# Softmax maxima subtracted by TensorE instead of VectorE, in a fused cross-attention and expert block on one core

## The chip, the cores and the metric

The kernel runs on 1 core of one Trainium2 chip. The metric is the time of one execution on the device in microseconds (us). A core has five engines with instruction streams of their own: TensorE (PE in the profile; its weight loads are PEld), VectorE (DVE), ScalarE (ACT), GpSimd (POOL) and SyncE (SP, which here issues transfers). They meet only at semaphores: an instruction may wait until a semaphore has reached a count, and counts one up when it is done.

## The reference

The input x has 2 x 1024 tokens of width 256. The block is a gated cross-attention onto 77 context tokens per batch, with 16 heads of 16, and then a gated mixture of 8 experts of which each token uses 2:

```
q = layernorm(x) @ q_w.T + q_b      # 16 heads of 16
k, v = context @ k_w.T + k_b, context @ v_w.T + v_b
scores = q.k / sqrt(16), masked keys -> -inf
probs = softmax(scores)             # exp(scores - max) / sum
x = x + tanh(g_xattn) * (probs @ v)
gate = softmax(layernorm(x) @ gate_w); the best 2 of 8, renormalised
x = x + tanh(g_ffn) * sum over the 2 of weight * gelu(h @ w1[e]) @ w2[e]
```

The change touches only the subtraction of the maximum inside the softmax.

## The kernel before, in words

The 2048 tokens are 16 tiles of 128 (NT = 16), one token per partition. The first part of the program is a software pipeline of 24 steps (`attention_steps`): in step s each engine works on several tiles at once, each at another stage. Tile s is normalised and turned, and its queries are made; tile s - 1 gets its scores; tile s - 2 its maximum and exponential; tile s - 3 its probabilities turned and multiplied with the values, the residual and the statistics of the second layernorm; tile s - 4 is normalised again; tile s - 5 gets its gate logits. Between these, VectorE does the routing of a group of 4 tiles in small operations that are drawn one at a time by `route()` (two steps of four have many: 9 and 10, 13 and 14, and so on), and ScalarE, VectorE and GpSimd split half an expert's weights per step into two float16 parts (L674 and L732 on ScalarE, L1358 on VectorE, L604 on GpSimd). The second part is the experts: 16 pairs of blocks of tokens and 7 single ones, a fixed number, each turned (L954), multiplied up (L983), put through gelu and multiplied down (L1001). Weights come in over SyncE's queue while the first steps run.

What sets the order is the text of the program: each engine has a function `step` that lists its work of a step, and each engine runs its list strictly in order. For one tile the stages of the softmax are these. TensorE writes the scores of 16 heads x 77 keys to `pS`, four banks of 308 columns (L927 puts in the mask, with one row of inputs per bank, on partitions 0, 32, 64 and 96; L933 adds the products). VectorE takes the maximum of each head (L1268) and subtracts it in two halves of two banks (L1276, called twice, with the copy L1284 of the queries' input between them), from PSUM to `prob` in SBUF. ScalarE takes the exponential in place (L713). In the next step TensorE turns the probabilities (L823, in three batches), ScalarE copies them out (L666, L668), TensorE multiplies them with the values (L832), and VectorE divides by the sum: the reciprocal L1307, then L1310, the residual L1317, the statistics L1323 and L1328.

In TensorE's list of a step come: two batches of L823, the turning for the gate (L852), the third batch of L823, the turning of tile s (L868), 16 values matmuls, 4 gate matmuls (L887), 4 values matmuls, the queries (L898), in routing steps the ranks (L910, L913), and the scores. The turnings L852 and L868 and the queries `pQ` share one PSUM bank, `pT`; ScalarE copies out L852's result in L686, L868's in L695, the queries in L721. VectorE makes the low part of the queries in L1338. `pS` is free for the next tile's scores when both halves are subtracted (`shift_done`).

## Time and profile before

| | |
|---|---|
| median of 3 runs | 415.59 us (413.56 to 416.4) |
| the profiled execution: its time | 412.41 us |
| its span | 410.4 us |
| TensorE, weight loads, VectorE busy | 85%, 76%, 65% of the span |
| ScalarE, GpSimd busy | 47%, 44% |
| mean granted clock of TensorE | 0.888 |

The shares of busy time are means over two parts that differ. Up to about 182 us the pipeline of tiles runs, and all engines have work; from there on TensorE works on the experts and the others serve it. In the slices of the page TensorE is at 9 tenths in every slice of the second part, and VectorE, ScalarE and GpSimd fall from 8 or 9 tenths to 4, 3 and 2. The chain of work that ended last is by 69% TensorE, of which L983 and L1001 of the expert part make 25% and 24%.

### The profile page before, as it was taken

What the parts mean: (1) busy time and instruction counts of PE and PEld (TensorE: products, weight loads), DVE (VectorE), ACT (ScalarE), POOL (GpSimd) and SP (SyncE); (2) the same over time, 40 slices, a digit from 0 to 9 for tenths busy, and PEclk for the clock granted to TensorE, in tenths of its full rate; (3) what the DMA queues carried; (4) which work ended last, traced back from release to release, by engine and by line L of the source; (5) the groups of instructions that cost most, each with busy time, mean ns of one, the idle gap of its engine ahead of it and who ended that gap; (6) DMA issues with size and microseconds to landing.
All of it is one profiled execution on the core that took longest, in us unless ns stands there. A gap on an engine that the chain in (4) does not pass through costs nothing.

```text
span 410.4 us, 10136 instructions
## 1 busy us (share of the span) xinstructions
PE 350.4 (85%) x3458; PEld 311.8 (76%) x3458; DVE 268.4 (65%) x689; ACT 194.9 (47%) x363; POOL 182.5 (44%) x258
## 2 busy tenths in 40 slices
PE   2748799978978895529999999999999999999990
PEld 1537687767767695427999889999999998999980
DVE  1689688888987989589654444444455556667730
ACT  2359988869786793023333233333333333323320
POOL 7436635474884787836022333333333322253331
PEclk9969886689686886558999999999999999999996
DMA  6999993000110121246233333333322222243212
GB/s 203 330 369 341 329 322 127 15 13 15 67 67 14 41 80 65 81 120 213 55 54 54 54 54 54 54 54 54 54 44 45 46 27 33 35 69 58 28 24 26
DMA packets 31143, 38.83 MB, mean 95 GB/s; under 512 B 3435, under 2 KB 27960, under 8 KB 31096
## 3 DMA queue, kind: packets, MB, share of 16 engines
q1 hardware_dynamic: 22856, 28.38, 21.6%
q0 software_dynamic: 7248, 9.72, 13.6%
q8 instruction: 31, 0.51, 0.5%
q10 hardware_dynamic: 992, 0.09, 0.2%
q14 instruction: 16, 0.13, 0.1%
HBM read 25.28 MB, written 12.90 MB: 93 GB/s over the span
## 4 chain that ended last, share of the span: by engine, by line
PE 69%; DVE 11%; ACT 6%; issue 5%; DMA 4%; POOL 2%; SPq 1%; POOLq 0%; DVEq 0%; ACTq 0%
PE pS L983 25%; PE pP L1001 24%; PE pO L832 5%; PE pP L823 4%; PE pT L898 2%; ACT W L732 2%; DMA prob<-in_v_b 2%; POOL token_rows L536 2%; DVE mx L1268 1%; PE pS L933 1%; PE pT L868 1%; PE pO L954 1%; DVE prob L1276 1%; PE pT L954 1%; DMA out<-rows,blk_tok 1%
## 5 line engine op out<-in xcount | busy, mean ns | idle before, releaser
L619 POOL DMA_INDIRECT out<-rows,blk_tok x39 | 62.5, 1602 | 148.9 <-ACT rows L757 127.4
L1001 PE MATMUL pP<-W 128*128 x936 | 105.8, 273 | 0.0
L1001 PEld LDWEIGHTS pP<-W 128*128 128x128 f16 x936 | 91.3, 98 | 10.4
L983 PE MATMUL pS<-probT,W 128*128 128x256 f16 x768 | 88.0, 275 | 0.1
L1513 DVE CAST W<-prob 128x512 f16<-128x512 f32 x78 | 33.7, 432 | 80.5 <-PE pP L1001 73.8
L983 PEld LDWEIGHTS pS<-probT,W 128*128 x768 | 75.8, 99 | 9.8 <-issue 0.5
L746 ACT ACTIVATE prob<-pS 128x512 f32<-128x512 f32 x78 | 46.6, 597 | 53.4 <-PE pS L983 53.4
L757 ACT ACTIVATE rows<-pP,blk_w 128x256 f32<-128x256 f32 x39 | 16.8, 472 | 88.6 <-PE pP L1001 88.6
L1515 DVE TENSOR_TENSOR W<-prob,W 128x512 f16<-128x512 f32 x78 | 54.1, 694 | 2.7
L604 POOL TENSOR_TENSOR W<-W 128x256 f16<-128x256 f32 x72 | 51.3, 741 | 7.5 <-ACT W L732 7.5
L832 PE MATMUL pO<-vbd,probT 128*128 128x51 f32 (+1 forms) x320 | 45.4, 296 | 0.0
L832 PEld LDWEIGHTS pO<-vbd,probT 128*128 128x128 f32 (+1 forms) x320 | 43.9, 216 | 0.2
L536 POOL DMA_INDIRECT token_rows<-rows,sloti x32 | 34.1, 1064 | 9.2 <-issue 8.7
L823 PE MATMUL pP<-ident,prob 128*128 128x128 f32 (+1 forms) x160 | 33.2, 356 | 5.3 <-ACT probT L666 4.0
L823 PEld LDWEIGHTS pP<-ident,prob 128*128 128x128 f32 (+1 forms) x160 | 24.2, 182 | 10.6 <-ACT probT L666 6.4
L674 ACT ACTIVATE W<-W 128x1024 f16<-128x1024 f32 x32 | 31.9, 1051 | 0.0
L666 ACT ACTIVATE probT<-pP 128x512 f32<-128x512 f32 (+1 forms) x48 | 22.7, 492 | 9.2 <-PE pP L823 8.7
L1276 DVE TENSOR_TENSOR prob<-pS,mx 128x616 f32<-128x616 f32 x32 | 25.2, 794 | 0.4
L898 PE MATMUL pT<-xnT,wqs 128*128 128x128 f16 x192 | 17.9, 260 | 8.5 <-DVE xnT L1284 8.5
L713 ACT ACTIVATE prob<-prob 128x1232 f32<-128x1232 f32 x16 | 19.6, 1224 | 10.8 <-DVE prob L1276 10.8
L898 PEld LDWEIGHTS pT<-xnT,wqs 128*128 128x128 f16 x192 | 16.0, 125 | 9.6 <-DVE xnT L1284 9.6
L1268 DVE TENSOR_REDUCE mx<-pS 128x16 f32<-128x1232 f32 x16 | 22.9, 1431 | 0.0
(195 smaller groups left out, 427.8 us busy)
## 6 DMA issues: line engine op xcount, KB each, us to landing
W<-in_w SPq DMA_DIRECT2D x16, 1024.0 KB, 5.9
rows<-token_rows SPq DMA_DIRECT2D x39, 132.5 KB, 2.7
X<-in_x SPq DMA_DIRECT2D x4, 512.0 KB, 9.0
out<-X SPq DMA_DIRECT2D x16, 128.0 KB, 2.3
token_rows<-wqs SPq DMA_DIRECT2D x8, 132.5 KB
out<-rows,blk_tok POOLq DMA_INDIRECT x39, 4.2
token_rows<-rows,sloti POOLq DMA_INDIRECT x32, 2.8
prob<-in_wkT SPq DMA_DIRECT2D x1, 256.0 KB, 3.2
```

Source lines behind the costliest of these rows:

```text
L536: pool.indirect_dma_start(out=xs[:, :], out_offset=bass.IndirectOffsetOnAxis(ap=sloti[:, g % 2, c, k:k + 1], axis=0), in_=rows[:, g % 2 * ...
L604: ins = pool.tensor_tensor(W[:, j * 2 + c, 1, n:n + PIECE], Wf[:, j * 2 + c + AHEAD, n:n + PIECE], W[:, j * 2 + c, 0, n:n + PIECE], ALU.su ...
L619: pool.indirect_dma_start(out=out[:, :], out_offset=bass.IndirectOffsetOnAxis(ap=blk_tok[:, n:n + 1], axis=0), in_=yb[:, i % 2, h, :], in_ ...
L674: act.activation(W[:, j * 2 + c, 0, :], Wf[:, j * 2 + c + AHEAD, :], ACT.Copy, scale=WSCALE).then_inc(w_hi, 1)
L746: act.activation(hid[:, n % NS, :], hbank[n % NS][:, 0:512], ACT.Gelu_apprx_tanh, scale=1.0 / WSCALE).then_inc(h_act, 1)
L823: mm = pe.transpose(pP[0:n, r % 2, (c - 4 * r) * P:(c - 4 * r + 1) * P], prob[:, ap, c * P:c * P + n], ident[:, :])
L832: mm = pe.matmul(pO[:, head0[c] * VW:(head0[c] + CH) * VW], probT[0:n, c * P:(c + 1) * P], vbd[0:n, at(b), c, :].rearrange("p o n -> p (o ...
L898: mm = pe.matmul(pQ[:, g * P:(g + 1) * P], wqs[:, ws, k, g * P:(g + 1) * P], xnT[:, a, xp, k, :], start=(n == 0), stop=(n == 3 * KD - 1))
L983: mm = pe.matmul(hbank[s % NS][:, m * w:(m + 1) * w], w1c, xT[:, xp, k, :], start=(n == 0), stop=(n == 3 * KD - 1))
L1001: mm = pe.matmul(ybank[i % 2][:, h * D:(h + 1) * D], hidS[:, s % NS, hp, m * w + h * P:m * w + (h + 1) * P], We[:, at(e), 2 + f // (KF // ...
L1513: dve.tensor_copy(hidS[:, n, 0, :], hid[:, n, :]).then_inc(h_hi, 1)
L1515: dve.tensor_tensor(hidS[:, n, 1, :], hid[:, n, :], hidS[:, n, 0, :], ALU.subtract).then_inc(h_lo, 1)
```

## The change

VectorE no longer subtracts. It splits each tile's 16 maxima into two bfloat16 parts, the rounded value and the rest (`mxs`, 128 x 32). TensorE turns them with a bfloat16 identity into `pQ` (32 x 128), ScalarE copies that to SBUF with its sign changed (`mxT`), and TensorE adds it to the scores in PSUM by four matmuls, one per bank, against `headrow`, a constant that holds a one where a row's head is the column's head, read 77 times over. The four products all take their rows from partitions 0 to 31. ScalarE then takes the exponential straight from `pS` to `prob`, and this now stands ahead of the two weight casts (L674 before) instead of behind them. `pS` is free when the exponential is done. Besides, the third batch of turned probabilities and its copies move ahead of the turning for the gate's copy, and the constant `chunkm` lies in a borrowed place. GpSimd makes the new constants at the start, and in the last steps a small computation (`deviation`) moves ahead by one scatter.

The core of the diff:

```diff
@@ scalar, step
                 if live(s - 3):
                     probabilities_out(s - 3, 0)
                     probabilities_out(s - 3, 1)
+                    probabilities_out(s - 3, 2)
                 t, a = s - 5, (u + 1) % 2
                 if live(t):
                     act.wait_ge(xn2T_ps, t + 1)
+                    act.wait_ge(mxT_ps, min(s - 1, NT))
...
                     act.activation(xn2T[:, a, :], pT[:, 0:D], ACT.Copy).then_inc(xn2T_sb, 1)
-                if live(s - 3):
-                    probabilities_out(s - 3, 2)
+                if live(s - 2):
+                    act.wait_ge(mxT_ps, s - 1)
+                    if some(s - 2):
+                        act.wait_ge(sub_ps, s - 2)
+                    act.activation(mxT[:, :], pQ[0:2 * H, 0:P], ACT.Copy, scale=-1.0).then_inc(mxT_sb, 1)
...
+                t, a = s - 2, u % 2
+                if live(t):
+                    act.wait_ge(sub_ps, t + 1)
+                    if some(t - 1):
+                        act.wait_ge(pt_ps, 3 * (t - 1))
+                    act.activation(prob[:, a, :].rearrange("p (r n) -> p r n", r=RG), pS[:, :, 0:SW], ACT.Exp,
+                                   scale=float(HD) ** -0.5 / QSCALE).then_inc(prob_ready, 1)
                 j = s - WS
...
-                t, a = s - 2, u % 2
-                if live(t):
-                    act.wait_ge(shift_done, t * 2 + 2)
-                    act.activation(prob[:, a, :], prob[:, a, :], ACT.Exp,
-                                   scale=float(HD) ** -0.5 / QSCALE).then_inc(prob_ready, 1)
@@ tensor, step
                     probabilities(0)
                     probabilities(1)
+                    probabilities(2)
...
-                if live(tp):
-                    probabilities(2)
+                t = s - 2
+                if live(t):
+                    pe.wait_ge(mx_split, t + 1)
+                    pe.wait_ge(xnT_lo, min(s, NT))
+                    pe.wait_ge(q_lo, NG * min(s, NT))
+                    if some(t):
+                        pe.wait_ge(mxT_sb, t)
+                    pe.matmul(pQ[0:2 * H, 0:P], mxs[:, :, :].rearrange("p s h -> p (s h)"), identb[:, :],
+                              start=True, stop=True).then_inc(mxT_ps, 1)
                 t, a = s, u % 2
                 if live(t):
                     pe.wait_ge(xn_ready, t + 1)
...
+                    if some(t - 1):
+                        pe.wait_ge(mxT_sb, t - 1)
...
                     mm.then_inc(xnT_ps, 1)
+                t = s - 2
+                if live(t):
+                    pe.wait_ge(mxT_sb, t + 1)
+                    for r in range(RG):
+                        mm = pe.matmul(pS[:, r, 0:SW], mxT[:, :], headrow[:, r * HR:(r + 1) * HR, :].broadcast_to([2 * H, HR, LK]),
+                                       start=False, stop=True, skip_group_check=True)
+                    mm.then_inc(sub_ps, 1)
...
-                    if some(t * 2):
-                        pe.wait_ge(shift_done, t * 2)
+                    if some(t):
+                        pe.wait_ge(prob_ready, t)
@@ vector, step
                     dve.wait_ge(max_done, t * 2 + 2)
-
-                    if some(t * 3 - 3):
-                        dve.wait_ge(pt_ps, t * 3 - 3)
-
-                    def shift(r0):
-                        dve.tensor_tensor(shifted[:, r0:r0 + 2, :, :], scores[:, r0:r0 + 2, :, :],
-                                          peak[:, r0:r0 + 2, :].rearrange("p r (h o) -> p r h o", o=1).broadcast_to([P, 2, HR, LK]),
-                                          ALU.subtract).then_inc(shift_done, 1)
-                    shift(0)
+                    dve.tensor_copy(mxs[:, 0, :], mx[:, a, :]).then_inc(mx_hi, 1)
                     route()
+                    dve.wait_ge(mx_hi, t + 1)
+                    dve.tensor_tensor(mxs[:, 1, :], mx[:, a, :], mxs[:, 0, :], ALU.subtract).then_inc(mx_split, 1)
...
-                t, a = s - 2, u % 2
-                if live(t):
-                    shift(2)
-                    route()
```

TensorE's list of step 5, from the turned probabilities to the gate, with the waits of each instruction. Before (`ident` is the identity, `rows` holds tile s - 5's normalised tokens, `xn` tile s's):

```order
L823 MATMUL pP<-ident,prob 128x128 [waits pt_sb,prob_ready]
L823 MATMUL pP<-ident,prob 128x128 x3
L852 MATMUL pT<-ident,rows 128x128 [waits q_lo,xnT_lo,xn2_ready]
L852 MATMUL pT<-ident,rows 128x128
L823 MATMUL pP<-ident,prob 128x128 [waits pt_sb]
L823 MATMUL pP<-ident,prob 80x128
L868 MATMUL pT<-ident,xn 128x128 [waits xnT_lo,q_lo,xn2T_sb,xn_ready]
L868 MATMUL pT<-ident,xn 128x128
L832 MATMUL pO<-vbd,probT 128x51 [waits pt_sb,att_done]
```

The same place in the changed kernel:

```order
L845 MATMUL pP<-ident,prob 128x128 [waits pt_sb]
L845 MATMUL pP<-ident,prob 80x128
L875 MATMUL pT<-ident,rows 128x128 [waits q_lo,xnT_lo,xn2_ready]
L875 MATMUL pT<-ident,rows 128x128
L884 MATMUL pT<-identb,mxs 32x128 [waits q_lo,mxT_sb,xnT_lo,mx_split]
L900 MATMUL pT<-ident,xn 128x128 [waits xnT_lo,mxT_sb,q_lo,xn2T_sb,xn_ready]
L900 MATMUL pT<-ident,xn 128x128
L906 MATMUL pS<-headrow,mxT 128x308 [waits mxT_sb]
L906 MATMUL pS<-headrow,mxT 128x308 x3
L854 MATMUL pO<-vbd,probT 128x51 [waits pt_sb,att_done]
```

L884 is new and waits for VectorE's split of the maxima of the same step (`mx_split`); L900 (L868 before) and the values behind it come after L884 and L906.

ScalarE's list of the same step, in the changed kernel, from the first copy of turned probabilities to the queries:

```order
L681 ACTIVATE probT<-pP 128x512 [waits o_ps,pt_ps]
L681 ACTIVATE probT<-pP 128x512 [waits pt_ps]
L681 ACTIVATE probT<-pP 128x128 [waits pt_ps]
L683 ACTIVATE probT<-pP 80x128
L703 ACTIVATE xn2T<-pT 128x256 [waits mxT_ps,xn2T_ps]
L708 ACTIVATE mxT<-pT 32x128 [waits sub_ps,mxT_ps]
L715 ACTIVATE xnT<-pT 128x256 [waits q_ps,xnT_ps]
L722 ACTIVATE prob<-pS 128x1232 [waits pt_ps,sub_ps]
L689 ACTIVATE W<-W 128x1024 [waits w_lo_v,w_lo,w_in1]
L689 ACTIVATE W<-W 128x1024
L743 ACTIVATE qT<-pT,qb 128x128 [waits s_ps,q_ps]
```

L703, the copy for the gate, now also waits for the turned maxima (`mxT_ps`); L722, the exponential, stands ahead of the weight casts L689.

## Rows read from the trace of the kernel before

**Rows 1.** Stretches: length, busy PE, PEld, DVE, ACT, POOL; PEclk, DMA share, GB/s.

```profile
44.30:79.40 35.10, 31.27 (x307) 27.77 (x308) 27.69 (x58) 29.42 (x54) 17.29 (x29) 0.75 0.58 199
155.40:182.50 27.10, 12.02 (x76) 10.91 (x77) 20.45 (x92) 5.58 (x11) 16.62 (x25) 0.54 0.25 80
182.50:410.00 227.50, 216.36 (x2118) 195.22 (x2118) 123.05 (x281) 73.22 (x140) 70.35 (x47) 0.97 0.31 55
```

**Rows 2.** The page's groups of instructions: busy, mean ns, idle before.

```profile
L1276 DVE TENSOR_TENSOR prob<-pS,mx 128x616 f32<-128x616 f32 x32 | 25.2, 794 | 0.4
```

**Rows 3.** Timeline of step 6: start, duration, engine, line, tiles [idle before].

```profile
55.25 1.43 DVE L1268 TENSOR_REDUCE mx<-pS 128x16 f32<-128x1232 f32 x1
...
56.65 0.41 PE L868 MATMUL pT<-ident,xn 128*128 128x128 f32 x2 [0.52 <-issue]
56.72 0.80 DVE L1276 TENSOR_TENSOR prob<-pS,mx 128x616 f32<-128x616 f32 x1
56.90 1.89 PE L832 MATMUL pO<-vbd,probT 128*128 128x51 f32 x16
57.10 0.38 ACT L695 ACTIVATE xnT<-pT 128x256 f16<-128x256 f32 x1 [0.23 <-PE pT L868]
...
59.71 0.26 DVE L1307 RECIPROCAL rsum<-pO 128x16 f32<-128x16 f32 x1 [0.75 <-PE pO L832]
...
60.28 0.31 PE L927 MATMUL pS<-maskrow,ones 1*128 1x308 bf16 x4
...
61.68 0.58 DVE L1338 SCALAR_TENSOR_TENSOR qT<-pT,qb,qT 128x128 f16<-128x128 f32 x2
...
63.38 1.43 DVE L1268 TENSOR_REDUCE mx<-pS 128x16 f32<-128x1232 f32 x1
```

**Rows 4.** Timeline of step 7.

```profile
62.41 0.41 PE L852 MATMUL pT<-ident,rows 128*128 128x128 f32 x2 [0.39 <-DVE qT L1338]
...
63.29 0.40 ACT L686 ACTIVATE xn2T<-pT 128x256 f32<-128x256 f32 x1
...
63.71 0.28 ACT L668 ACTIVATE probT<-pP 80x128 f32<-80x128 f32 x1
63.79 0.41 PE L868 MATMUL pT<-ident,xn 128*128 128x128 f32 x2 [0.37 <-issue]
...
67.67 1.48 PE L898 MATMUL pT<-xnT,wqs 128*128 128x128 f16 x12
67.91 0.26 DVE L1307 RECIPROCAL rsum<-pO 128x16 f32<-128x16 f32 x1 [0.91 <-PE pO L832]
```

**Rows 5.** Timeline, maximum and turning of steps 3 and 15, first and last of 13 pairs.

```profile
31.49 1.43 DVE L1268 TENSOR_REDUCE mx<-pS 128x16 f32<-128x1232 f32 x1
...
32.05 0.38 PE L868 MATMUL pT<-ident,xn 128*128 128x128 f32 x2
...
136.98 0.41 PE L868 MATMUL pT<-ident,xn 128*128 128x128 f32 x2 [0.37 <-ACT xn2T L686]
...
138.19 1.43 DVE L1268 TENSOR_REDUCE mx<-pS 128x16 f32<-128x1232 f32 x1
```

**Rows 6.** Timeline of routing step 9: small dependent operations and the ranks behind them.

```profile
88.19 0.21 DVE L1113 TENSOR_TENSOR chosen<-desc,rv_f 128x32 bf16<-128x32 f32 x1
88.43 0.17 DVE L1116 TENSOR_TENSOR pick<-chosen 128x32 bf16<-128x32 bf16 x1
...
88.66 0.18 PE L913 MATMUL pS<-pick,before 128*128 128x8 bf16 x1 [2.58 <-DVE pick L1116]
```

**Rows 7.** The chain that ended last: one piece of the expert part, 256 columns each.

```profile
192.58 5.24 PE pS L983 x48
```

**Rows 8.** Timeline of step 17: values, last maximum, reciprocal.

```profile
151.73 1.96 PE L832 MATMUL pO<-vbd,probT 128*128 128x51 f32 x16
...
155.36 1.43 DVE L1268 TENSOR_REDUCE mx<-pS 128x16 f32<-128x1232 f32 x1
...
158.72 0.24 DVE L1307 RECIPROCAL rsum<-pO 128x16 f32<-128x16 f32 x1
```

More of the change, by code:

```diff
@@ L66, in flamingo_moe_block @@
     GT = UNROLL
-    CONSTS = 11
+    CONSTS = 13
+    IDENTS = 5
     WS = 2
@@ L154, in flamingo_moe_block @@
         ident16 = sb("ident16", [P, P], F16)
+        identb = sb("identb", [P, P], BF16)
+        headrow = sb("headrow", [2 * H, H, 1], BF16)
+        mxs = sb("mxs", [P, 2, H], BF16)
+        mxT = sb("mxT", [2 * H, P], BF16)
         before = sb("before", [P, P], BF16)
@@ L167, in flamingo_moe_block @@
         stat1 = xn2T[:, :, :].rearrange("p a d -> p (a d)")[:, 0:NT * 6].rearrange("p (t s) -> p t s", t=NT)
+        chunkm = xn2T[:, :, :].rearrange("p a d -> p (a d)")[:, NT * 6:NT * 6 + NC * CH].rearrange("p (c h) -> p c h", c=NC)
         mv1 = sb("mv1", [P, NT, 2], F32)
@@ L271, in flamingo_moe_block @@
         max_done = sem("max_done")
-        shift_done = sem("shift_done")
+        mx_hi = sem("mx_hi")
+        mx_split = sem("mx_split")
+        mxT_ps = sem("mxT_ps")
+        mxT_sb = sem("mxT_sb")
+        sub_ps = sem("sub_ps")
         prob_ready = sem("prob_ready")
@@ L444, in _ @@
             pool.memset(ident16[:, :], 0.0).then_inc(const_made, 1)
+            pool.memset(identb[:, :], 0.0).then_inc(const_made, 1)
+            pool.memset(headrow[:, :, :], 0.0).then_inc(const_made, 1)
             pool.memset(neghalf[:, :], -0.5).then_inc(const_made, 1)
@@ L454, in _ @@
             pool.wait_ge(const_made, CONSTS)
-            for t in (ident, ident16):
+            for t in (ident, ident16, identb):
                 pool.affine_select(out=t[:, :], in_=t[:, :], compare_op=ALU.not_equal, fill=1.0, base=0,
                                    pattern=[[-1, P]], channel_multiplier=1).then_inc(ident_made, 1)
+            pool.affine_select(out=headrow[:, :, 0], in_=headrow[:, :, 0], compare_op=ALU.not_equal, fill=1.0, base=0,
+                               pattern=[[-1, H]], channel_multiplier=1).then_inc(ident_made, 1)
+            pool.wait_ge(ident_made, 4)
+            pool.affine_select(out=headrow[:, :, 0], in_=headrow[:, :, 0], compare_op=ALU.not_equal, fill=1.0, base=-H,
+                               pattern=[[-1, H]], channel_multiplier=1).then_inc(ident_made, 1)
             pool.affine_select(out=headm[:, :, 0], in_=headm[:, :, 0], compare_op=ALU.is_ge, fill=0.0, base=0,
@@ L560, in scatter_while_last_tile @@
                 scatter(1, grp)
+                deviation(s, u)
                 pool.wait_ge(xn2_ready, NT - 1)
-                scatter(2, grp, (0,))
-                deviation(s, u)
-                scatter(2, grp, (1,))
+                scatter(2, grp)
                 pool.wait_ge(xn2_ready, NT)
@@ L793, in _ @@
             mm.then_inc(v_ps, 1)
-            pe.wait_ge(ident_made, 2)
+            pe.wait_ge(ident_made, IDENTS)
             pe.wait_ge(wq_lo, 1)
@@ L905, in step @@
                     pe.wait_ge(pick_ready, grp + 1)
-                    pe.wait_ge(shift_done, 2 * min(s - 1, NT) if isinstance(s, int) else (s - 1) * 2)
+                    pe.wait_ge(prob_ready, min(s - 1, NT))
                     for k in range(GT + 1):
```

2 lines of the change are left out of this document (removed).

## The prediction

> **What bounds the kernel now.** I read the page's busy shares first, then a table by stretches, then the timeline of single steps. The expert part, from about 182 us on, is TensorE alone at 95% busy and full clock [rows 1], and nothing in it is edited. So the change is decided in the attention steps, 24.7 to 182.5 us. There no engine is full: in 44.3 to 79.4 us TensorE is busy 31.3 of 35.1 us, VectorE 27.7, ScalarE 29.4 [rows 1]. With three engines between 79 and 89% no sum of busy time decides; the period of a step is set by who waits for whom, and I follow one step link by link.
>
> A step s runs from one maximum (L1268) to the next. Step 6 takes 63.38 - 55.25 = 8.13 us [rows 3]. TensorE turns tile s's normalised rows (L868) 1.40 us after the maximum began, then does the values, the gate, the queries (L898) and the scores. VectorE waits 0.75 us for the values, starts the reciprocal (L1307) 3.06 us after L868, L1338 1.97 us later, and the next maximum 1.70 us after that [rows 3]. The reader should see that nothing before L868 needs this step's maximum. L868 hangs on L1338 of the step before, by way of L852 and the copy of L686: 62.41, 63.29, 63.79 us in step 7 [rows 4]. Weight work (L1358) and the maximum run beside that, so TensorE can be ahead of VectorE: in step 15 L868 starts 1.21 us before the maximum [rows 5].
>
> **What goes.** Two subtractions per tile, 32 of 794 ns, 25.2 us [rows 2]. Start to start they take about 1.5 us of a step of VectorE. That is the most that the change can give back.
>
> **What comes, per step of one tile.** (a) VectorE: a cast and a subtraction of 128x16, each waiting for the one before. Small dependent operations of routing start 0.24 us apart [rows 6]; I take 0.21 each, 0.42. Bounds: 0.17 (one duration) and 0.25 each. (b) TensorE: one turning of 32x128 in bfloat16, waiting for (a); the small bfloat16 matmul takes 0.18 us [rows 6], the two large float32 turnings 0.41 [rows 3], and I take 0.18. (c) ScalarE: a copy of 32x128; the 80x128 copy takes 0.28 us [rows 4], I take 0.27. (d) TensorE: four matmuls of 308 columns. (e) The exponential now reads PSUM and stands ahead of the two weight casts; a 1232 wide one stays at about 1.2 us, I cost its size at nothing. Cover for the move: the queries reach ScalarE later than the casts end; if not, up to 1.9 us.
>
> For (d) two rows give different prices. Today's four 308-column mask matmuls take 0.31 us together [rows 3]; but each has one row of inputs on a strip of its own, whereas all four new ones read the same 32 rows of `mxT`. The expert matmuls stream 48 x 256 columns in 5.24 us, 0.427 ns a column [rows 7], so 1232 columns are 0.53 us at 2.4 GHz and 1.05 at 1.2 GHz. I take 0.53. The Trainium skill (TensorEngine Tiling (Array Packing), Tiling Modes) says that products of at most 32 rows can run as four independent tiles of the array, each tied to its own partitions. A reader who takes that for a promise here would set 0.31, and the sum would be 16 x 0.22 = 3.5 us lower; the operands' common partitions speak against it.
>
> **The new wait.** In TensorE's order (b) stands ahead of L868, and it waits for step s's own maximum. Behind it queue L868, (d), values, gate, queries, scores. ScalarE's copy for the gate also waits for (b). So L868 starts, counted from the maximum: 1.47 (maximum, start to next [rows 3]) + 0.42 + hop 0.10 + 0.18 + hop 0.04 + gate copy 0.27 + (c) 0.27 + hop 0.11 = **2.86 us**. Hops are from rows: DVE pick to PE 0.06, L852 behind L1338 0.15, L695 behind L868 0.04 [rows 3, 4, 6]. The circle is closed: the next maximum stands behind L1358, that behind L1338, that behind the values, those behind L868. A plain step is 2.86 + 0.53 + 3.06 + 1.97 + 1.70 = **10.1 us**, where step 6 had 8.1. At 1.2 GHz, with L868 to L1307 at 4.12 as in step 7 [rows 4], 11.7.
>
> **The sum.** Each step's gain in time is (new lead of L868 over the maximum - old lead) + (d) - what VectorE was late anyway. Old leads of steps 3 to 15, from 13 pairs of rows, of which the first, the last and those of steps 6 and 7 stand in [rows 3 to 5]: 0.56, 0.52, 2.81, 1.40, 0.41, 1.62, 2.87, 2.31, -1.21, 0.96, 2.27, 2.57, -1.21. New: 2.86; in step 5, where two scaled weight tiles hold ScalarE, 3.4; in the routing steps 9, 10, 13, 14 some 0.5 more (3.3 to 3.45) for the routing operations between maximum and split. The differences sum to 23.9 us. (d): 13 x 0.53, and as much again in the four steps (5, 7, 8, 15) whose queries took 1.48 at the low clock: 9.0. Late anyway: where L1307 found the values (the last L832) long done, 1.75 in step 11, 1.7 in 15, and 0.1, 0.45, 0.6, 0.4 in 3, 4, 9, 13, 5.0 us go off. One routing slot per step is lost, 4 x 0.2. Step 2: its L868 ran ahead too, and the weight casts move behind the exponential, +2.1. Steps 16 and 17 have no L868, but their values now stand behind (d), 3.4 us after the maximum. In step 17 they had started 3.6 us before it [rows 8] and L1307 came 3.36 after it; now at 3.39 + 2.81 = 6.2: +2.85, which routing hands on to L558 and the last scatters. Step 16 likewise +2.4. Together 23.9 + 9.0 - 5.0 + 0.8 + 7.4 = **36 us**. Start and expert part 0: the five more constant instructions of GpSimd run in the first 10 us, while the weights are still awaited, and the ranks of the experts are not touched. GpSimd's moved L548 in step 18 shifts by one scatter within the same eight; 0.
>
> The profiled execution took 412.4 us (span 410.4), 3.2 below the median of 415.6. Sum 448.4 on its own scale, 451.6 on the median's; I say **449**.
>
> **Rivals.**
> Clock. The granted clock is a mean of 0.75 between the levels of 1.2 and 2.4 GHz in 44.3 to 79.4 us, 0.54 where TensorE is busy 44% of the time, 0.97 at 95% [rows 1]. In the new step TensorE is idle from the end of its turnings until (b), some 2 us, and busy about 7.7 of 10.1. If nearly all steps fall to 1.2 GHz, about ten more steps pay 1.6: 464 us. The Trainium skill (TensorE: Matmul & The Clock Gate, Part 1) says that the clock falls to half when TensorE idles and is released by sustained work; by it this rival would come true if the new gaps are long enough. The trace bears it half out: step 6 ran at full clock with short gaps, step 7 at half with shorter ones [rows 3, 4]. Chance 0.12.
> Mild. VectorE, freed of 1.1 us, gets far enough ahead for (b) to find its maxima ready. Then only (b), (c), (d) and their hops are paid, 0.7 to 1.0 us in 16 steps: 424 to 428. Against it: the next maximum waits for L1338 of the step that (b) holds up, so it can't get ahead. Chance 0.07.
> Faster. VectorE is what ends the step: where L1307 finds the values done (steps 3, 4, 9, 11, 13, 15, 17), 1.5 - 0.4 = 1.1 us per step come off, and with 10 and 14, nearly so, 10 us: 402. This decides from the point where a step's VectorE work outlasts 2.86 + 0.53 + 3.06 us between maximum and reciprocal. Today the stretch is 3.2 to 6.7 us with the subtractions in it; even the longest, in routing step 9, is under the 7.1 that its new lead gives. Chance 0.06.
> Nothing: gains in routing steps and losses in plain ones cancel, 412 to 418. Chance 0.04.
>
> **Numbers.** Forecast 0.71, own range 436 to 461: low if every hop is at its lower bound, (d) costs 0.31 and the clock stays high; high with the dear values and half of the clock's loss. The range for 8 in 10 takes in part of the clock rival and leaves the mild one and the faster one out: 430 to 464. A measurement of this kernel tells about 1% from no change. Faster by over 1% 0.06, within 0.04, slower 0.90.
>
> **What would show it.** (b) idles ahead of itself, released by VectorE, about 2 us in each step; the lead of L868's counterpart over the maximum is 2.8 to 3.5 in every step and never negative; the four matmuls take 0.5 to 0.6 us at full clock; VectorE idles 2 us or more ahead of the reciprocal; plain steps of 10 us; the expert part as long as before. Wrong would be: a maximum that begins well ahead of the previous step's weight work, or (b) that starts without a wait; then the circle isn't closed. A PEclk under 0.65 would be the clock rival.

## The result, and the profile after

The changed kernel takes **501.65 us** (median of 4 runs, 499.0 to 503.2), the kernel before in the same call 415.9. The ratio is 1.207, 95% interval [1.199, 1.215]: 86 us slower. The forecast was 449 us; the direction and the closed circle were right, the size was not. Medians here and below are over all executions of a kernel, while ratios and their intervals leave out those more than 1.5% above the kernel's fastest. The changed kernel's profiled execution has a span of 501.3 us against 410.4.

The page of the changed kernel. In section 2 each digit is a fortieth of the span; in the groups the columns are busy us, mean ns, idle us before and who ended it:

```profile
PEclk9996556665556655657565899999999999999997
...
L854 PE MATMUL pO<-vbd,probT 128*128 128x51 f32 (+1 forms) x320 | 70.6, 401 | 0.0
...
L564 POOL TENSOR_SCALAR ve<-mv 128x1 f32<-128x1 f32 x16 | 4.5, 283 | 116.7 <-DVE mv L1356 116.7
L1335 DVE RECIPROCAL rsum<-pO 128x16 f32<-128x16 f32 x16 | 4.1, 257 | 75.0 <-PE pO L854 75.0
...
L1316 DVE TENSOR_TENSOR xnT<-pT,xnT 128x256 f16<-128x256 f32 x16 | 6.8, 425 | 35.6 <-ACT xnT L715 35.6
```

The granted clock is low from slice 4 to 22, nearly all through the attention steps, and near full behind them. The 320 values matmuls (L854, L832 before) are the same instructions as in the kernel before, where their group took 45.4 us, 296 ns each; now 70.6 and 401. Their group on the page of the kernel before:

```profile
L832 PE MATMUL pO<-vbd,probT 128*128 128x51 f32 (+1 forms) x320 | 45.4, 296 | 0.0
```

VectorE, which no longer subtracts, sits idle 75.0 us ahead of the reciprocal (L1335; L1307 before, where its waits for the values came to 8.6 us).

Stretches (columns as in [rows 1]). The first is the kernel before, from the first maximum to the last. The other two are the changed kernel: the same stretch, and most of the expert part.

```profile
24.74:155.36 130.62, 110.30 (x1170) 96.93 (x1170) 112.05 (x268) 107.09 (x194) 80.37 (x118) 0.79 0.38 130
...
29.18:239.24 210.06, 172.84 (x1223) 140.03 (x1223) 100.67 (x267) 113.69 (x207) 82.52 (x126) 0.59 0.22 75
280.00:500.00 220.00, 209.43 (x2083) 190.07 (x2081) 116.33 (x251) 71.12 (x137) 65.76 (x41) 0.99 0.30 50
```

Between the first and the last maximum the kernel before spent 130.6 us at a granted clock of 0.79. The changed one spends 210.1 at 0.59: **79.4 of the 90.9 us** between the two spans lie here. 7.1 lie behind the last maximum (262.1 against 255.0 us; in it the second matmuls of the experts, L1040 and L1001 before, take 201.4 us from the first start to the last in both kernels) and 4.4 ahead of the first (29.18 against 24.74). The last need not be an effect of the change: the first maximum stands at 29.20 us in the wait-alone kernel below, whose start is that of the kernel before, and at 25.19 us in one that has the changed kernel's start (e13). So it varies from one profiled execution to another, with the same start of the program.

Step 6 of the changed kernel, to be laid beside [rows 3]:

```profile
78.98 2.74 POOL L619 TENSOR_TENSOR W<-W 128x256 f16<-128x256 f32 x4 [0.41 <-ACT W L754]
...
79.24 1.44 DVE L1306 TENSOR_REDUCE mx<-pS 128x16 f32<-128x1232 f32 x1
...
80.70 0.43 DVE L1309 CAST mxs<-mx 128x16 bf16<-128x16 f32 x1
81.17 0.59 DVE L1312 TENSOR_TENSOR mxs<-mx,mxs 128x16 bf16<-128x16 f32 x1
81.81 0.23 PE L884 MATMUL pT<-identb,mxs 128*32 128x128 bf16 x1 [1.01 <-DVE mxs L1312]
82.14 0.38 ACT L703 ACTIVATE xn2T<-pT 128x256 f32<-128x256 f32 x1 [1.29 <-PE pT L884]
82.42 0.25 ACT L708 ACTIVATE mxT<-pT 32x128 bf16<-32x128 f32 x1
82.88 0.41 PE L900 MATMUL pT<-ident,xn 128*128 128x128 f32 x2 [0.83 <-ACT xn2T L703]
83.22 0.70 PE L906 MATMUL pS<-headrow,mxT 32*128 32x308 bf16 x4
...
83.85 2.95 PE L854 MATMUL pO<-vbd,probT 128*128 128x51 f32 x16
...
88.54 0.26 DVE L1335 RECIPROCAL rsum<-pO 128x16 f32<-128x16 f32 x1 [4.05 <-PE pO L854]
...
92.21 1.44 DVE L1306 TENSOR_REDUCE mx<-pS 128x16 f32<-128x1232 f32 x1
```

The links are those of the forecast, in its order: maximum, split, turning (L884, waiting for VectorE), gate copy, mxT, rows (L900), four subtractions (L906), values, reciprocal, next maximum. But the step takes 12.97 us, not 10.1. L900 starts 3.64 us after the maximum, not 2.86: cast and subtraction of 128x16 take 1.06 us from start to end, beside GpSimd's L619. From L900 to the reciprocal are 5.66 us, and here the clock fell within the step: it is 1.00 in the 1.62 us from L900 on and 0.52 in the 4.04 us from there to the reciprocal. The fall comes in the work behind the gap, not in the gap.

In step 11 of the changed kernel the clock is low all the way from L900 to the reciprocal:

```profile
150.99 1.43 DVE L1306 TENSOR_REDUCE mx<-pS 128x16 f32<-128x1232 f32 x1
...
152.46 0.17 DVE L1309 CAST mxs<-mx 128x16 bf16<-128x16 f32 x1
...
152.66 0.18 DVE L1312 TENSOR_TENSOR mxs<-mx,mxs 128x16 bf16<-128x16 f32 x1
152.90 0.29 PE L884 MATMUL pT<-identb,mxs 128*32 128x128 bf16 x1 [2.48 <-DVE mxs L1312]
...
154.01 0.66 PE L900 MATMUL pT<-ident,xn 128*128 128x128 f32 x2 [0.82 <-ACT xn2T L703]
...
154.60 1.20 PE L906 MATMUL pS<-headrow,mxT 32*128 32x308 bf16 x4
...
155.73 3.66 PE L854 MATMUL pO<-vbd,probT 128*128 128x51 f32 x16
...
161.13 0.26 DVE L1335 RECIPROCAL rsum<-pO 128x16 f32<-128x16 f32 x1 [5.26 <-PE pO L854]
```

The sixteen first values matmuls take 3.66 us against 1.89 in [rows 3]; L900 to the reciprocal takes 7.12, where the forecast had 3.59 at the full and 5.17 at the low clock. The granted clock of that stretch is 0.50, the level of 1.2 GHz:

```profile
154.01:161.13 7.12, 7.12 (x33) 6.07 (x34) 0.75 (x3) 3.47 (x4) 2.89 (x3) 0.50 0.22 79
```

The split takes only 0.38 us, with no tensor operation of GpSimd beside it.

TensorE's waits in the changed kernel (total us, times, longest):

```profile
PE pT L884 <- DVE mxs L1312: 24.4, 11, 5.7
PE pT L900 <- ACT xn2T L703: 9.1, 11, 0.8
```

In the kernel before, TensorE waited 4.1 us in all ahead of L868, none of it for a maximum of the same step, and 0.4 of it, once, for the copy for the gate (L686, now L703). The first of these waits is new, the second all but new.

### The profile page after: what moved, and what is told of

Same layout as the page of the kernel before. It is cut to its first block, busy times and chain, and to the rows that moved or that the text cites. A ratio compares the mean times of both kernels' runs of the same rounds, so it can differ in the third digit from the quotient of the medians.

```text
span 501.3 us, 10371 instructions
## 1 busy us (share of the span) xinstructions
PE 421.8 (84%) x3538; PEld 361.8 (72%) x3538; DVE 255.6 (51%) x689; ACT 201.8 (40%) x379; POOL 183.7 (37%) x263
## 4 chain that ended last, share of the span: by engine, by line
PE 62%; DVE 12%; DMA 9%; issue 8%; ACT 4%; POOL 2%; SPq 1%; POOLq 0%; DVEq 0%; ACTq 0%
PE pS L1022 18%; PE pP L1040 17%; PE pO L854 13%; DMA out<-rows,blk_tok 6%; PE pS L906 3%; DVE W L1386 2%; DVE mx L1306 2%; PE pO L926 2%; PE pT L900 2%; DMA prob<-in_v_b 2%; PE pP L845 1%; PE pT L937 1%; POOL token_rows L552 1%; ACT W L754 1%; DVE stat L1351 1%
## 5 line engine op out<-in xcount | busy, mean ns | idle before, releaser
L634 POOL DMA_INDIRECT out<-rows,blk_tok x39 | 64.6, 1655 | 149.0 <-ACT rows L779 117.6
L1040 PE MATMUL pP<-W 128*128 x936 | 105.8, 273 | 0.0
L1040 PEld LDWEIGHTS pP<-W 128*128 128x128 f16 x936 | 91.2, 98 | 10.5
L854 PEld LDWEIGHTS pO<-vbd,probT 128*128 128x128 f32 (+1 forms) x320 | 66.8, 312 | 6.5 <-issue 6.5
L854 PE MATMUL pO<-vbd,probT 128*128 128x51 f32 (+1 forms) x320 | 70.6, 401 | 0.0
L619 POOL TENSOR_TENSOR W<-W 128x256 f16<-128x256 f32 x72 | 50.6, 733 | 14.8 <-ACT W L754 14.8
L564 POOL TENSOR_SCALAR ve<-mv 128x1 f32<-128x1 f32 x16 | 4.5, 283 | 116.7 <-DVE mv L1356 116.7
L1335 DVE RECIPROCAL rsum<-pO 128x16 f32<-128x16 f32 x16 | 4.1, 257 | 75.0 <-PE pO L854 75.0
L845 PE MATMUL pP<-ident,prob 128*128 128x128 f32 (+1 forms) x160 | 38.3, 410 | 3.6 <-ACT probT L681 3.5
L845 PEld LDWEIGHTS pP<-ident,prob 128*128 128x128 f32 (+1 forms) x160 | 27.9, 208 | 11.4 <-ACT probT L681 7.8
L689 ACT ACTIVATE W<-W 128x1024 f16<-128x1024 f32 x32 | 31.9, 1047 | 0.0
L743 ACT ACTIVATE qT<-pT,qb 128x128 f16<-128x128 f32 x32 | 10.0, 363 | 45.9 <-PE pT L937 45.9
L937 PE MATMUL pT<-xnT,wqs 128*128 128x128 f16 x192 | 23.7, 314 | 2.0 <-DVE xnT L1316 2.0
L1316 DVE TENSOR_TENSOR xnT<-pT,xnT 128x256 f16<-128x256 f32 x16 | 6.8, 425 | 35.6 <-ACT xnT L715 35.6
```

The costliest lines, as they stand in the source:

```text
L619: ins = pool.tensor_tensor(W[:, j * 2 + c, 1, n:n + PIECE], Wf[:, j * 2 + c + AHEAD, n:n + PIECE], W[:, j * 2 + c, 0, n:n + PIECE], ALU.su ...
L634: pool.indirect_dma_start(out=out[:, :], out_offset=bass.IndirectOffsetOnAxis(ap=blk_tok[:, n:n + 1], axis=0), in_=yb[:, i % 2, h, :], in_ ...
L689: act.activation(W[:, j * 2 + c, 0, :], Wf[:, j * 2 + c + AHEAD, :], ACT.Copy, scale=WSCALE).then_inc(w_hi, 1)
L845: mm = pe.transpose(pP[0:n, r % 2, (c - 4 * r) * P:(c - 4 * r + 1) * P], prob[:, ap, c * P:c * P + n], ident[:, :])
L854: mm = pe.matmul(pO[:, head0[c] * VW:(head0[c] + CH) * VW], probT[0:n, c * P:(c + 1) * P], vbd[0:n, at(b), c, :].rearrange("p o n -> p (o ...
L937: mm = pe.matmul(pQ[:, g * P:(g + 1) * P], wqs[:, ws, k, g * P:(g + 1) * P], xnT[:, a, xp, k, :], start=(n == 0), stop=(n == 3 * KD - 1))
```

## The experiments

Two theories were set against each other. **Circle**: each step costs what the new wait and the new links are long, at whatever clock. **Clock**: the gaps of the new wait also keep TensorE at 1.2 GHz, and that is the larger part. A third, **work**, was that the added columns lie on the path.

| kernel | us | ratio to before, 95% | first to last maximum, us | clock there |
|---|---|---|---|---|
| before | 415.9 | 1 | 130.6 | 0.79 |
| e6_work: before + columns | 419.1 | 1.003 [1.000, 1.006] | 138.1 | 0.84 |
| e8_beforefill | 416.7 | 0.996 [0.991, 1.002] | 133.0 | 0.86 |
| e12_exporder: before + order | 434.7 | 1.054 [1.046, 1.061] | 151.2 | 0.69 |
| e1_wait: before + wait | 449.3 | 1.084 [1.073, 1.095] | 159.6 | 0.72 |
| e7_waitfill: e1 + filler | 441.0 | 1.058 [1.051, 1.066] | 149.8 | 0.84 |
| e14_waitorder: wait, order | 456.5 | 1.095 [1.087, 1.104] | 165.0 | 0.69 |
| e15_allthree: wait, order, columns | 463.7 | 1.116 [1.107, 1.124] | 173.9 | 0.73 |
| the change | 501.7 | 1.207 [1.199, 1.215] | 210.1 | 0.59 |
| e13_expback | 495.7 | 1.191 [1.183, 1.200] | 206.1 | 0.59 |
| e4_strips | 491.3 | 1.185 [1.176, 1.194] | 196.9 | 0.61 |
| e9_onepart | 484.4 | 1.174 [1.164, 1.183] | 196.7 | 0.58 |
| e2_fill: change + 12, 12 | 483.5 | 1.162 [1.149, 1.174] | 195.6 | 0.74 |
| e17_fillonly: change + 36, 14 | 474.7 | 1.149 [1.142, 1.155] | 184.3 | 0.93 |
| e16_morefill: e13 + 36, 14 | 474.9 | 1.136 [1.127, 1.144] | 186.2 | 0.91 |
| e3_late | 457.6 | 1.108 [1.096, 1.120] | 169.5 | 0.64 |
| e5_both: late, strips | 442.4 | 1.057 [1.049, 1.066] | 155.4 | 0.71 |
| e10_lean: e5, one part | 440.1 | 1.064 [1.053, 1.075] | 153.7 | 0.68 |
| e11_leanfill: e10 + filler | 450.3 | 1.082 [1.070, 1.094] | 159.2 | 0.79 |

The last two columns are from each kernel's own profiled execution.

A step can be cut into three stretches, and their starts read from the timeline. The sums over steps 3 to 15, in us:

| kernel | maximum to turning of the rows (L868, later L900) | turning to reciprocal | reciprocal to next maximum |
|---|---|---|---|
| before | 15.9 | 47.8 | 50.2 |
| e1_wait | 33.5 | 55.1 | 49.5 |
| e7_waitfill | 34.1 | 44.7 | 49.9 |
| the change | 47.4 | 86.8 | 50.0 |
| e17_fillonly | 59.9 | 49.8 | 50.9 |
| e3_late | 27.2 | 52.0 | 68.3 |

The first stretch is where the new wait is paid, the second holds the subtracting matmuls and the values. The fillers of e7 and e17 stand in the first, so the second shows what the clock alone does to the same instructions.

### The wait alone, and with the gap filled

e1 is the kernel before with one wait of TensorE ahead of L868; nothing else is added:

```diff
+                if live(s - 2):
+                    pe.wait_ge(shift_done, 2 * (s - 2) + 1)
                 t, a = s, u % 2
```

> The kernel before with one wait added and nothing else: TensorE starts the turning of a step's rows (L868) only when VectorE has done the first half of the same step's subtraction, 2.3 us after the maximum began. Theory of the circle (a wait for the step's own maximum, ahead of the values, closes a circle through the reciprocal, the low part of the queries and the weight work): the lead of the turning over the maximum is at least 2.4 us in every step, and the time rises by 16 to 20 us, to about 432, if the clock stays as it was. Theory of the clock (the gap that the wait opens lets TensorE fall to 1.2 GHz, and the float32 values then take 217 instead of 117 ns each): 445 to 465, PEclk 0.55 to 0.65 in the steps. Theory of the work (the added matmuls and copies make the loss, not the wait): within 1% of before, since no work is added.

Its own waits of TensorE:

```profile
PE pT L870 <- DVE prob L1278: 23.1, 9, 5.3
```

449.3 us: +8%, for one wait, without a single new instruction on TensorE. The rows start 2.3 us after the maximum in the plain steps (3.2 in step 5) and 2.9 to 3.0 in the routing ones. The circle's own price (about 432) is passed: the clock went from 0.79 to 0.72 with it. By the table the wait itself costs 33.5 - 15.9 = 17.6 us, within the 16 to 20 of the circle, and the stretch behind it 7.3 us more. e7 puts matmuls that compute nothing ahead of the same wait:

```diff
+                    for _ in range(16):
+                        pe.matmul(pO[:, 300:428], ones[:, :], ones[:, :], start=True, stop=True, ...)
                     pe.wait_ge(shift_done, 2 * (s - 2) + 1)
```

> The wait-alone kernel (449 us, granted clock 0.72 between first and last maximum) with sixteen filler matmuls of 128 columns ahead of the wait, about 1 us at 2.4 GHz, so that TensorE is busy while the maximum is computed. Clock theory: the clock rises to 0.8 or more in those steps and the time falls to 428-440 in spite of the work. Circle theory (the wait costs by its own length, the clock is a bystander): 449-456. If fillers outlast the wait and the clock doesn't rise: over 456.

441.0 us at a clock of 0.84. More work, and 8 us less time (11 by the ratios): the turning comes no sooner (34.1 us), but turning to reciprocal falls from 55.1 to 44.7. So the clock is no bystander.

### The work alone, and a check on the kernel before

e6 has eleven such matmuls ahead of the values of the kernel before, about the change's columns, and no wait:

> The kernel before with TensorE's added work alone: eleven more bfloat16 matmuls of 128 columns (1,408 columns; the change adds 1,360) ahead of the values of each step, into columns that nobody reads, and no new wait. Work theory: 0.7 us at 2.4 GHz and 1.2 at 1.2 GHz in each of 15 steps, all on the path, +10 to +18 us, 426-434. Rival, the columns lie in time in which TensorE would wait for the queries or the scores anyway: 415-422. Third, they raise the granted clock (0.79 before) and pay for themselves: 410-416.

+0.3%, within what can be told from nothing. The work rival falls for the kernel before, though its window grew by 7.5 us in the profiled execution, which had a span of 418.5 us against 410.4. e8 has ten matmuls ahead of the queries and ten ahead of the scores, in the places where TensorE waits:

> The kernel before with ten filler matmuls of 128 columns ahead of the queries and ten ahead of the scores, where TensorE waits (12 and 6 us in its table of waits). If its clock of 0.79 between first and last maximum costs it time that busy work gives back: 403-412. If VectorE and the routing steps set the pace there and fillers only lengthen the plain steps: 418-428.

No difference, at a clock of 0.86 instead of 0.79. Where no closed circle runs through TensorE, lifting its clock by fillers gained nothing; whether the fillers' own time ate a gain was not told apart.

### The gap of the change, filled

e2 and e17 put filler matmuls of 128 columns ahead of L884 and behind it (12 and 12; 36 and 14):

```diff
+                    for _ in range(36):
+                        pe.matmul(pO[:, 300:428], identb[:, :], identb[:, :], start=True, stop=True, ...)
                     pe.wait_ge(mx_split, t + 1)
...
                               start=True, stop=True).then_inc(mxT_ps, 1)
+                    for _ in range(14):
+                        pe.matmul(pO[:, 300:428], identb[:, :], identb[:, :], start=True, stop=True, ...)
```

> The changed kernel with 12 small bfloat16 matmuls of 128 columns ahead of the turned maxima and 12 behind it, into unused columns of the bank of the values, so that TensorE is busy in its two gaps. They add work and take no wait away. Theory of the clock: the granted clock in the steps rises from 0.55 to 0.8 or more, 16 values matmuls take 1.9 us instead of 3.5, and the time falls by 25 to 40 us, to 460 to 477. Theory of the circle alone (the gap costs its own length and no more): the fill comes on top where it outlasts the gaps, 503 to 525. Theory of the work: 505 to 525 too.

> The changed kernel with 36 and 14 filler matmuls in the two gaps and the exponential where the change puts it. If the order stays worth the 6 us that it is worth without fillers: 478-484 against 475 with the exponential behind the casts. If the order costs its 21 us again once the clock is high: 490-500. If the clock was the only loss and the order none: 470-477.

e2: 483.5. e17: 474.7, with 800 matmuls more than the change and 27 us less (24 by the ratios). The page and the stretch of e17:

```profile
L854 PE MATMUL pO<-vbd,probT 128*128 128x51 f32 (+1 forms) x320 | 44.0, 288 | 0.0
```

```profile
25.87:210.19 184.32, 155.88 (x1973) 135.10 (x1973) 102.56 (x267) 112.62 (x207) 84.31 (x126) 0.93 0.27 94
```

The values take 288 ns again. Step 6 of e17, to be laid beside step 6 above and [rows 3]:

```profile
70.15 1.44 DVE L1315 TENSOR_REDUCE mx<-pS 128x16 f32<-128x1232 f32 x1
...
73.80 0.41 PE L909 MATMUL pT<-ident,xn 128*128 128x128 f32 x2
...
74.15 0.70 PE L915 MATMUL pS<-headrow,mxT 32*128 32x308 bf16 x4
...
77.74 0.26 DVE L1344 RECIPROCAL rsum<-pO 128x16 f32<-128x16 f32 x1 [2.32 <-PE pO L854]
...
80.27 1.22 DVE L1395 SCALAR_TENSOR_TENSOR W<-W 128x1024 f16<-128x1024 f32 x1
...
81.41 1.44 DVE L1315 TENSOR_REDUCE mx<-pS 128x16 f32<-128x1232 f32 x1
```

Step 8 of e17, where VectorE's weight work (L1395, L1358 before) does not stand ahead of the next maximum:

```profile
93.00 1.43 DVE L1315 TENSOR_REDUCE mx<-pS 128x16 f32<-128x1232 f32 x1
...
96.64 0.41 PE L909 MATMUL pT<-ident,xn 128*128 128x128 f32 x2
...
96.99 0.70 PE L915 MATMUL pS<-headrow,mxT 32*128 32x308 bf16 x4
...
100.54 0.26 DVE L1344 RECIPROCAL rsum<-pO 128x16 f32<-128x16 f32 x1 [2.29 <-PE pO L854]
...
103.30 1.44 DVE L1315 TENSOR_REDUCE mx<-pS 128x16 f32<-128x1232 f32 x1
```

Step 6 takes 11.26 us: 3.65 to the turning, 3.94 to the reciprocal (at a clock of 0.97), 3.67 to the next maximum. The forecast's 10.1 was 2.86, 3.59 and 3.67, added up from this same step of the kernel before. Step 8 takes 10.30, but its last stretch is 2.76, as in step 8 of the kernel before, and 2.86 + 3.59 + 2.76 would be 9.2. In steps 11 and 15, whose split is the fast one of 0.38 us, the three are 2.95, 3.90 and 3.67: 10.5. So at the full clock the circle has the links that were forecast, and a step costs 0.4 to 1.2 us more than the sum.

The fillers are not free: in seven steps they outlast the split by 0.4 to 2.7 us (step 9: the split ends 2.97 us after the maximum, the turning starts at 5.68), and maximum to turning comes to 12.5 us more than in the change (59.9 against 47.4). Turning to reciprocal comes to 86.8 - 49.8 = **37.0 us** less, with the same instructions in it: that is what the low clock costs there, in 13 steps. As measured, with the fillers' price in it, the window gains 26 us.

e16 was meant to be e17, but its kernel also holds the exponential behind the weight casts (as e13), which its expectation does not name; it is to be compared with e13, and lies 21 us under it (23 by the ratios).

> The changed kernel with 36 and 14 filler matmuls of 128 columns in the two gaps (the earlier run had 12 and 12 and gave 483.5), some 2 and 0.8 us at 2.4 GHz. Clock theory: the clock between first and last maximum goes over the 0.74 of that run, and the time stays at or under it in spite of twice the work: 465-483. Circle theory: the fillers outlast the wait, 490-515.

### The order on ScalarE

The change also moved the exponential ahead of the weight casts. e12 does that alone in the kernel before; e13 undoes it alone in the change.

```diff
+                t, a = s - 2, u % 2
+                if live(t):
+                    act.wait_ge(shift_done, t * 2 + 2)
+                    act.activation(prob[:, a, :], prob[:, a, :], ACT.Exp, ...).then_inc(prob_ready, 1)
                 j = s - WS
                 if live(j):
                     act.wait_ge(w_in[j % 2], j * 8 + 16 - j % 2 * 8)
...
-                (the same lines behind the casts)
```

> The kernel before with one move of the change alone: on ScalarE the exponential stands ahead of the weight casts instead of behind them. It waits for both subtractions of VectorE there and the casts wait with it. If the order is worth nothing: 413-420. If the casts come late for POOL and VectorE and lengthen the routing steps: 420-435. If the earlier probabilities shorten the steps: 400-412.

Waits in e12:

```profile
ACT prob L700 <- DVE prob L1276: 32.9, 16, 5.2
POOL W L604 <- ACT W L732: 19.2, 14, 6.3
```

434.7 us. ScalarE waits 32.9 us for the second subtraction (10.8 before), with the casts queued behind it, and GpSimd 19.2 us for scaled weights (7.5 before). An edit that the forecast let go under a cover, at nothing, costs some 20 us by itself; the clock fell from 0.79 to 0.69 with it, and what of the 20 is the clock was not measured apart. In the change it costs less:

> The changed kernel with the exponential back behind the weight casts on ScalarE, as in the kernel before, and nothing else moved. If the order costs here what it costs alone in the kernel before (21 us): 478-484. If the exponential now stands between subtraction and the next turning, so that its place no longer matters: 497-505. If it is later on the closed circle for the casts ahead of it: over 505.

495.7: 6 us less than the change, at the edge of telling, and between two of the expectations. With the gaps filled it is worth as little: e17 and e16 have medians of 474.7 and 474.9 and ratios of 1.149 and 1.136, so 0 to 5 us.

### Do the parts add up?

> The kernel before with both moves and no new work: TensorE waits for the first subtraction ahead of the turning of the next rows, and the exponential stands ahead of the weight casts. The two alone gave +32 and +21 us. If they add up: 465-473. If they overlap in the same idle time: 449-460. If they compound through the clock: over 475, with a granted clock under 0.65 between first and last maximum.

> The same with the eleven matmuls of 128 columns ahead of the values that cost 1 us by themselves. If the work stays free: within 4 us of wait and order. If it is on the path now that each step is a closed circle, 0.7 us at the full and 1.2 at the low clock in 15 steps: 10 to 18 us more than these. What then still lacks to 501 is the chain turning, copy, four matmuls and the split on VectorE.

Wait and order together give 456.5. By the ratios, each to the kernel before in its own call, the two cost 8.4% and 5.4% alone and 9.5% together. So they overlap, and nothing compounds. The columns, free in the kernel before, cost 7 us now, less than the path theory's 10 to 18. From e15 to the change 38 us remain: the split, the turning, the copy of mxT and four matmuls that wait for it, and the clock falling from 0.73 to 0.59 with them.

### The links of the chain

e9 lets the reduction write one bfloat16 part itself. Cast and second part go; what is subtracted cancels in the division by the row sum, so the second part was never needed.

```diff
-                    peak = mx[:, a, :].rearrange("p (r h) -> p r h", r=RG)
+                    peak = mxs[:, 0, :].rearrange("p (r h) -> p r h", r=RG)
...
-                    dve.tensor_copy(mxs[:, 0, :], mx[:, a, :]).then_inc(mx_hi, 1)
-                    dve.tensor_tensor(mxs[:, 1, :], mx[:, a, :], mxs[:, 0, :], ALU.subtract).then_inc(mx_split, 1)
```

> The changed kernel with the maxima in one bfloat16 part, which the reduction writes itself: no copy and no second part on VectorE (what is subtracted cancels in the division by the row sum). The circle loses 1.2 us of VectorE's work a step (the cast 0.43 us, the subtraction 0.59, and what lies between them). If that is all it is worth, 15 to 18 us less than the change, 483-488; if the shorter wait also lifts the granted clock (0.59 between first and last maximum), more than its own length, 465-480. If the two operations are off the path: 495-505.

484.4, 17 us less than the change, 14 by the ratios (in every fourth step two routing operations stand ahead of the maximum here). That is about the length by which the circle became shorter, and the clock stayed at 0.58. e4 holds the maxima in four copies, so that each of the four subtracting matmuls reads 32 rows of its own:

```diff
-  mxT[:, :], headrow[:, r * HR:(r + 1) * HR, :].broadcast_to([2 * H, HR, LK])
+  mxT[r * 32:(r + 1) * 32, :], headrow[r * 32:(r + 1) * 32, r * HR:(r + 1) * HR, :].broadcast_to([32, HR, LK])
```

> The changed kernel with the turned maxima in four copies on partitions 0, 32, 64 and 96, so that each of the four subtracting matmuls has 32 rows of its own. If matmuls on the same 32 rows run one after another and on different rows side by side, the group of four falls from 1.20 us (0.70 at full clock) to 0.44 (0.31) as the mask matmuls have it, and on the closed circle all of it comes off each step: 8 to 13 us less, 488 to 494. If the rows make no difference the group stays at 1.20 and the time at 501. VectorE's two small operations write 64 instead of 16 columns, up to 0.1 us more each; GpSimd makes six more constants at the start, up to 1.2 us.

491.3. Timeline of e4, one group at the low and one at the full clock:

```profile
96.07 0.44 PE L906 MATMUL pS<-headrow,mxT 32*128 32x308 bf16 x4
...
109.56 0.31 PE L906 MATMUL pS<-headrow,mxT 32*128 32x308 bf16 x4
```

The granted clock is 0.50 in the first group and 1.00 in the second. They take 0.44 and 0.31 us, against 1.20 and 0.70 in the change: the 0.31 that the forecast gave for a side by side run is what strips of their own give, and with the operands on the same rows the four took more than twice as long, which fits that they run one after another. The Trainium skill (TensorEngine Tiling (Array Packing), Tiling Modes) says that each tile reads and writes specific partitions and that different tiles can work in parallel. Both measurements agree with it. 16 groups times 0.39 to 0.76 are 6 to 12 us; 10 were gained (9 by the ratios).

### The turning and the subtraction in another place

e3 puts L884 and L906 behind the last values matmul and ahead of the queries, and mxT and the exponential behind the weight casts.

> The changed kernel with another order: on TensorE the turned maxima and the four subtracting matmuls stand behind the last values matmul and ahead of the queries, on ScalarE the copy of the turned maxima and the exponential stand behind the two weight casts and ahead of the queries' copy. The same work, but the values and the reciprocal no longer wait for the step's own maximum. Theory of the circle: the gap ahead of the turned maxima goes, the reciprocal is free of it, steps of 7.5 to 9 us, 405 to 435 in all. Theory of the work: the 1 us of new work per step and its hops stay on TensorE, 470 to 495. Theory of the clock as a thing of its own (the four matmuls and not the gap bring it down): PEclk stays at 0.55, above 460.

> The changed kernel with both of its costs on TensorE's order reduced: the turning and the subtraction behind the values (as in the run of the late place) and the four subtracting matmuls on four strips of 32 rows. If the strips save their 10 us per run wherever the subtraction stands, 442-452 us; if the four matmuls lie on the path only while the step is a closed circle, no better than the late place alone, 452-460. It would have to reach under 415 to beat the kernel before; neither theory expects that.

> The kernel of the late place with strips (442 us), and with the maxima in one part written by the reduction, so that each strip holds four rows and VectorE has no added work at all. Late, the turning waits at few steps, so that the 1.2 us are partly hidden: 428-438. If the closed circle is gone with it and the clock comes back to 0.79: 412-428. Under 412 would beat the kernel before.

> The same with sixteen filler matmuls of 128 bfloat16 columns (some 1 us at 2.4 GHz) ahead of the turning of the maxima. If the granted clock still sets a part of the time, 5 to 15 us less than the lean kernel without them; if not, the same to 10 us more.

e3 gives back 44 us of the 86 (457.6; 41 by the ratios), e5 with strips gives 442.4. Neither theory had e3: from step 3 on the rows are turned 0.3 to 4.0 us behind the maximum, while the clock is still 0.64. The table of stretches shows where its loss now lies. Of 33.6 us more than before in steps 3 to 15, 11.3 lie between maximum and turning, 4.2 between turning and reciprocal, and 18.1 between the reciprocal and the next maximum. There VectorE waits 22.0 us for the queries' copy (2.3 before), which in e3's list on ScalarE stands behind the copy of mxT and the exponential, and these wait for TensorE's turning and subtraction. That this is the circle that is left is read from the order and the waits; no run took it away.

Without the split (e10) nothing more is gained: 440.1, the same ratio within the intervals. In e10 TensorE's turning of the maxima waits for VectorE only once (4.1 us). Fillers, which helped where TensorE waited for the maximum, cost 7 to 10 us here (e11, 450.3; the intervals of e10 and e11 just touch), although they raised the clock from 0.68 to 0.79: they stood ahead of work that was ready. No version of the change beats the kernel before; the nearest (e5) is 5 to 7% slower.

## Why the forecast was right and wrong, by its own steps

The forecast's sum, 36 us on the spans, against the 90.9 that came:

| term | forecast | measured |
|---|---|---|
| steps 3 to 15, maximum to turning (the leads) | +23.9 | +31.5 |
| steps 3 to 15, turning to reciprocal: (d) 9.0, less 5.0 that was late anyway | +4.0 | **+39.0** |
| steps 3 to 15, reciprocal to next maximum: routing slots | +0.8 | -0.2 |
| step 2 | +2.1 | +3.0 |
| step 16 | +2.4 | +6.2 |
| behind the last maximum | +2.85 | +7.1 |
| ahead of the first maximum | 0 | +4.4 |

- **Direction and circle: right.** (b) waits for VectorE in 11 steps, 2.2 us each; the rows' lead over the maximum is 2.6 to 4.5 us, never negative; VectorE idles 5 us a step ahead of the reciprocal. e1 shows that the wait by itself makes the kernel slower.
- **The step that failed: turning to reciprocal, priced at +4.0 us because TensorE's clock was taken to stay as it was.** It came to +39.0. With the clock lifted by fillers (e17) the same term is 49.8 - 47.8 = +2.0, so at the full clock the term as a whole was priced high enough, and 37.0 us are the low clock.
- **"At 1.2 GHz, with L868 to L1307 at 4.12 as in step 7": why the clock rival was priced too low as well.** With (d) the forecast had 5.17 us for this stretch at the low clock; step 11 of the change took 7.12. In step 7 of the kernel before, the first ten values matmuls still ran at the full clock (in 1.22 us, granted clock 1.00), the rest of the sixteen at a mean of 0.65, and only what followed at 0.50. The penalty of a low step is 7.12 - 3.90 (e17, step 8) = 3.2 us, not 1.6.
- **The clock rival's chance, 0.12, and its "ten more steps": the second half of it.** A 5 or a 6 stands in 18 of the 19 slices from 4 to 22. The forecast's own sign for this rival, under 0.65, came true with 0.59. The Trainium skill (TensorE: Matmul & The Clock Gate, Part 1) says that idling drops the clock to half and sustained work releases it, and e7 and e17 agree: idle gaps went with the low level, fillers lifted it. The forecast took the step at the full clock as the normal case, although the clock was at 0.79 already with shorter gaps.
- **The sum at the full clock, 10.1 us a plain step: the right links, 0.4 to 1.2 us too short.** Beside the same step 6 in e17 (11.26 us), the lead is 3.65 for 2.86 and turning to reciprocal 3.94 for 3.59; reciprocal to next maximum is 3.67, as forecast.
- **(a) 0.42**: measured 0.38 in step 11 and 1.06 in step 6. e9, which takes the split away, gains 14 to 17 us, about 1 a step.
- **(d), one after another: right**; 0.70 us for 0.53 and 1.20 for 1.05. e4 shows what side by side would have been.
- **(e) at nothing: wrong by itself** (e12, some 20 us), worth about 6 us in the change. The cover named, that the queries come after the casts, was looked at for ScalarE alone; the casts feed GpSimd and VectorE.
- **Steps 16 and 17 and the end: too low,** by 3.8 and 4.2 us. The reciprocal stands 9.39 us after the last maximum (6.2 forecast), its sixteen values at the low clock in 3.65 us.
- **The expert part as long as before: right**, clock 0.99.

The measured terms exceed the forecast's by 54.9 us. 35.0 are the failed step, 7.6 the leads (the split beside GpSimd's tensor work is 0.6 us of it in a step), 13.3 step 2, step 16, the end and the start together, and -1.0 the routing slots. How much of the end is the low clock was not measured apart.

## What to carry to other kernels

Before an operation that waits for another engine is put into an in-order queue, follow what stands behind it until it comes back to the thing waited for: a circle closed there turns every link into period, and it costs even with no work added. When a new gap opens on TensorE, price the whole stretch behind it at the low clock from a row where all of it was slow, and take that case for the likely one if the trace before already shows the low level with shorter gaps. Filler matmuls tell the two apart in one run: if they make the kernel faster, the clock was part of it; if not, nothing is shown, for they take time themselves.

## What the runs showed of the hardware

- Matmuls without use ahead of a wait made two kernels faster: 449 to 441 us (e7), 502 to 475 (e17). Ahead of ready work they made one slower, 440 to 450 (e11; 7 us by the ratios, at the edge of telling).
- Small VectorE operations (128x16) took 0.17 and 0.18 us where no tensor operation of GpSimd ran beside them and 0.43 and 0.59 in step 6, where L619 did. That the one slows the other is a reading of where they coincide; it wasn't tested apart.
- In step 6 of the change the granted clock was 1.00 for the first 1.62 us of work behind the gap and 0.52 in the next 4.04: it fell while TensorE was busy.
- The four matmuls on the same 32 rows took 0.70 us at the full clock and 1.20 at the low; on four strips 0.31 and 0.44.
- Sixteen float32 values matmuls took 1.89 us at the full clock and 3.66 at the low one.
